# A pre-norm decoder block with a selective scan: softplus in one ScalarE function, scan batches written out, a ring of four weight pieces, twelve halved units a batch

## The chip, the cores and the metric

The kernel runs on one core of a Trainium2 chip. A core has five engines with instruction streams of their own: TensorE (PE; its weight loads are shown as PEld), VectorE (DVE), ScalarE (ACT), GpSimd (POOL) and SyncE (SP), which here only issues DMAs. They meet through semaphores. The metric is the device time of one execution in microseconds (us); the median of three runs of the kernel before is 833.73 us (833.02 to 834.58).

## What is computed

Input x has 8 batches of 112 rows of 512. Three blocks follow each other, each with a LayerNorm ahead and a residual behind:

```python
# 1. selective scan (d_inner 1024, 16 states, dt_rank 128)
proj = norm(x) @ W_in + b_in;  hidden, gate = split(proj)
conv = silu(causal_depthwise_conv(hidden, conv_w, conv_b))
dt_in, Bm, Cm = split(conv @ W_x)
delta = softplus(dt_in @ W_dt + b_dt)
h_t = exp(delta_t * A) * h_{t-1} + (delta_t * conv_t) * B_t;   y_t = sum_n(h_t * C_t)
x = x + ((y + conv * d_param) * silu(gate)) @ W_out + b_out
# 2. attention over 375 cached rows of ctx and the 112 new ones, one head of 512
x = x + softmax(q k^T / sqrt(512)) v @ wo^T
# 3. feed-forward 512 -> 2048 -> 512, weights rounded to -1, 0, 1 (scale: mean |w|),
#    activations rounded to 8 bits (scale: max |row|)
x = x + bitlinear(gelu(bitlinear(norm(x), w1)), w2)
```

## The kernel before

**The scan stage** takes up to about 514 us. A batch has 16 units (`UNITS`); a unit is two of the eight 128-channel tiles by four of the 16 states. Every engine runs `period(b, ...)` for each batch, which steps through 16 slots, and in a slot it does the units that are due by a lag (`LAGS`) and the pieces of the next batch that `SLOTS` puts there. So each engine's order is fixed by hand. For a unit ACT computes the decays (8 exponentials, line 1156) into a ring `dA` of `RA` = 4; DVE multiplies the inputs (line 1450) and scans (line 1467) into a ring `h` of 8; POOL multiplies by C (line 1025) and, in the units of `halved`, adds the two halves of the states (line 1029); PE sums the states into `yb` by matmuls with the identity (line 1293), four of them, or two for a halved unit; DVE gates a group of four units (line 1486).

In the same period the next batch is prepared in a ping-pong of PE and ACT: PE `project_hidden` (slot 0, line 1227), ACT `keep_hidden` (slot 2), PE `mix_taps` (slots 3 and 4, line 1244), ACT `keep_mixed` (slot 5, line 1074, in two halves), PE `project_gate` (6 and 7), ACT `silus` (8, lines 1087 and 1093), PE `project_x` (9), ACT `keep_xp` (10), PE `project_dt` (11), ACT `keep_z` (12, line 1118, in two halves). The output projection of the batch before (`project_out`, slots 13 and 14, line 1304) uses the bank that the first half of `keep_z` frees, and waits for it (`z_ready`).

Softplus is spread out: ACT `exp_of` (slot 12: Abs, Exp, Identity), DVE `softplus_sum` (14, line 1414), DVE `softplus_lost` (15, line 1421), ACT `ln_of` (15, line 1135), DVE `softplus` (slot 1 of the next period, line 1428). POOL waits for the three DVE steps and for `dtx` (line 1437) in `after_shared`. Batches 1 to 6 run in a hardware loop of three rounds with two periods each.

**The attention stage** follows a barrier. It takes the batches in four pairs; PE's order in `period(j, ...)` sets it, with the later half of pair j-1 woven into pair j. ACT, DVE and POOL prepare the feed-forward weights beside it: eight pieces of 1 MB (four of w1, four of w2) are loaded into two buffers `raw` so that ACT can add up their absolute values (`sum_abs`, line 339); PE totals them (line 715); then all eight are loaded a second time for DVE to round (`ternary`, 16 turns, lines 450 to 455), POOL stores each turn, and SP reads the two results back with a DMA transpose (lines 278 and 284).

**The feed-forward stage** takes seven tiles of 128 rows in `ffn_period`; DVE's chain (quantise a tile's input, rescale, quantise the hidden layer) runs through it. Its first five tiles' moments are taken before the last pair is done, the last two tiles' behind it.

## Time and profile before

| | |
|---|---|
| median of three runs | 833.73 us |
| profiled execution | 836.5 us, of which the span is 834.6 |
| scan stage, attention, feed-forward | 0 to 514, 515 to 751, 751 to 835 us |
| PE, DVE, ACT, POOL busy in the span | 84%, 73%, 67%, 45% |

The shares are averages over three stages with different limits. A row of the timeline is: start, duration, engine, line, operation, output<-input, shapes, count, and in brackets the engine's idle time before it with what ended that. A row of the windows is: span, then busy time of PE, PEld, DVE, ACT and POOL with instruction counts, the granted clock, the DMA share and GB/s. A row of the groups is: line, engine, operation, names, shapes, count, busy us and mean ns, idle time before and what ended it. One fp32 matmul of the kernel is two records of a PE row.

### The profile page before, as it was taken

How to read it: one execution, taken by the hardware profiler on the slowest of the kernel's cores; microseconds unless marked ns; L12 is line 12 of the kernel's file. 1: busy time of each engine (PE TensorE's matmuls, PEld its weight loads, DVE VectorE, ACT ScalarE, POOL GpSimd, SP SyncE). 2: the span in 40 equal slices, each digit the busy share in tenths (PEclk: the TensorE clock that was granted, in tenths of full speed). 3: DMA queues.
4: the chain of work that ended last, by engine and by line, in shares of the span. 5: the costliest groups of instructions: out<-in, count | busy, mean ns of one | idle time of the engine just before them, and what ended most of it. 6: DMA issues, size and time to landing. Idle time of an engine off the chain costs nothing. (4 is left out here: it accounts for less than half of the span.)

```text
span 834.6 us, 12409 instructions
## 1 busy us (share of the span) xinstructions
PE 703.7 (84%) x4248; PEld 586.4 (70%) x4248; DVE 610.9 (73%) x673; ACT 556.2 (67%) x1543; POOL 372.6 (45%) x242
## 2 busy tenths in 40 slices
PE   4888699998998999989984696859379989984995
PEld 4788598797896987978963465739349779652442
DVE  5559799999999999999999995150115654627883
ACT  2539999999999999999999762432201011117882
POOL 1317478689687786886877961000001201000000
PEclk9989799999999999999998698979769999898998
DMA  9820200302002003020027002952422495611001
GB/s 249 281 101 1 89 2 2 111 1 89 24 0 89 22 1 111 0 89 22 0 89 265 18 22 64 245 152 103 153 90 93 151 251 175 186 38 47 27 26 38
DMA packets 38068, 73.39 MB, mean 88 GB/s; under 512 B 19361, under 2 KB 20385, under 8 KB 35970
## 3 DMA queue, kind: packets, MB, share of 16 engines
q1 hardware_dynamic: 33410, 51.82, 19.8%
q0 software_dynamic: 4608, 20.97, 8.1%
q8 instruction: 23, 0.38, 0.2%
q14 instruction: 27, 0.22, 0.1%
HBM read 57.17 MB, written 11.42 MB: 82 GB/s over the span
## 5 line engine op out<-in xcount | busy, mean ns | idle before, releaser
L1025 POOL TENSOR_TENSOR h<-h,bc 128x896 f32<-128x896 f32 x126 | 263.4, 2090 | 131.2 <-DVE h L1467 72.5
L1156 ACT ACTIVATE dA<-dt,a_neg 128x111 f32<-128x111 f32 x1024 | 292.6, 376 | 9.0 <-DVE h L1467 7.9
L1467 DVE TENSOR_TENSOR_SCAN h<-dA,u 128x896 f32<-128x896 f32 x128 | 257.1, 2010 | 11.7 <-ACT dA L1156 11.7
L1293 PE MATMUL yb<-h,ident 128*128 128x224 f32 x736 | 168.2, 377 | 28.3 <-POOL h L1029 13.1
L1293 PEld LDWEIGHTS yb<-h,ident 128*128 128x128 f32 x736 | 142.8, 202 | 46.7 <-issue 15.4
L1450 DVE TENSOR_TENSOR u<-u,bc 128x896 f32<-128x896 f32 x128 | 140.5, 1098 | 4.9 <-DVE u L1437 1.3
L1227 PE MATMUL pre<-hT,w_in 128*128 (+1 forms) x960 | 113.1, 278 | 1.8 <-DMA w_in<-in_L_attn_W_in_dram 1.5
L1227 PEld LDWEIGHTS pre<-hT,w_in 128*128 128x128 f32 x960 | 112.8, 195 | 2.2 <-issue 1.6
L1029 POOL TENSOR_TENSOR h<-h 128x448 f32<-128x448 f32 x70 | 79.3, 1133 | 5.5
L1304 PE MATMUL pre<-w_out,ym 128*112 128x512 f32 x128 | 58.3, 597 | 8.1 <-ACT z L1118 7.2
L1244 PE MATMUL pre<-hid,diag 128*128 128x112 f32 x512 | 59.8, 276 | 3.0 <-ACT hid L1067 3.0
L1244 PEld LDWEIGHTS pre<-hid,diag 128*128 128x128 f32 x512 | 58.8, 192 | 4.7 <-ACT hid L1067 4.7
L305 POOL DMA_DIRECT2D raw<-in_L_ffn_w_dram x16 | 11.0, 686 | 97.9 <-ACT w2T L339 88.1
L316 POOL DMA_DIRECT2D t_dram<-tern x16 | 10.1, 628 | 91.5 <-DVE tern L455 91.5
L361 ACT ACTIVATE prob<-kb,nmx 112x487 f32<-112x487 f32 x8 | 5.3, 664 | 67.7 <-DVE nmx L489 67.7
L1304 PEld LDWEIGHTS pre<-w_out,ym 128*112 128x112 f32 x128 | 22.1, 178 | 34.8 <-issue 28.4
L628 PE MATMUL kb<-kvT,qT 128*112 128x375 f32 x64 | 23.2, 508 | 11.3 <-ACT kvT L355 10.4
L722 PE MATMUL kb<-woT,oT 128*112 128x512 f32 x64 | 32.7, 670 | 0.0
L750 PE MATMUL kb<-w2T,hqT 128*128 128x512 bf16 x112 | 28.1, 409 | 3.1 <-ACT hqT L431 3.1
L1257 PE MATMUL pre<-conv,w_x 128*128 128x112 f32 (+1 forms) x224 | 26.8, 278 | 2.0 <-ACT gate L1093 2.0
L1257 PEld LDWEIGHTS pre<-conv,w_x 128*128 128x128 f32 (+1 forms) x224 | 25.3, 157 | 3.3 <-issue 2.5
L628 PEld LDWEIGHTS kb<-kvT,qT 128*112 128x112 f32 x64 | 11.8, 188 | 21.0 <-ACT kvT L355 10.6
(177 smaller groups left out, 971.2 us busy)
## 6 DMA issues: line engine op xcount, KB each, us to landing
raw<-in_L_ffn_w_dram POOLq DMA_DIRECT2D x16, 1024.0 KB, 9.6
bc<-bc_dram SPq DMA_DIRECT2D x8, 1792.0 KB, 6.4
kv<-in_ctx_dram SPq DMA_DIRECT2D x6, 750.0 KB
w_in<-in_L_attn_W_in_dram SPq DMA_DIRECT2D x8, 512.0 KB, 6.6
t_dram<-tern POOLq DMA_DIRECT2D x16, 256.0 KB, 4.4
w_out<-in_L_attn_W_out_dram SPq DMA_DIRECT2D x1, 2048.0 KB, 13.9
x_dram<-x SPq DMA_DIRECT2D x8, 224.0 KB, 2.3
w_in<-x_dram SPq DMA_DIRECT2D x1, 1792.0 KB, 22.3
```

The source lines that it names most:

```text
L628: nc.tensor.matmul(bank[0:L, 0:S], qT[:, k, q, :], kvT[:, k, :], start=(k == 0), stop=(k == KD - 1))
L722: i = nc.tensor.matmul(bank[0:L, :], oT[:, k, q, :], woT[:, k, :], start=(k == 0), stop=(k == KD - 1))
L1025: i = nc.gpsimd.tensor_tensor(states, states, of_states(bc[p], 1, k), ALU.mult)
L1029: i = nc.gpsimd.tensor_tensor(states[:, :, 0:NU // 2, :], states[:, :, 0:NU // 2, :], states[:, :, NU // 2:NU, :], ALU.add)
L1156: i = nc.scalar.activation(dA[:, k % RA, (c * NU + n) * L + 1:(c * NU + n + 1) * L], dt[p][:, ct, 1:L], ACT.Exp, scale=a_neg[:, ct, state: ...
L1227: i = nc.tensor.matmul(dst[:, c * L:(c + 1) * L], w_in[:, k, (first + c) * P:(first + c + 1) * P], turned(b, k), start=(k == 0), stop=(k = ...
L1244: i = nc.tensor.matmul((pre1, pre0)[half][:, c * L:(c + 1) * L], diag[:, k, 4 * half + c, :], hid[:, 4 * half + c, k:k + L], start=(k == 0 ...
L1257: i = nc.tensor.matmul(pre1[0:m, lo:lo + L], w_x[:, c, first:first + m], conv[p][:, c, :], start=(c == 0), stop=(c == CT - 1))
L1293: i = nc.tensor.matmul(yb[g % 2][:, 0:NC * L].rearrange("p (c t) -> p c t", c=NC), ident[:, :], h[:, k % RH, :, n, :], start=False, skip_g ...
L1304: i = nc.tensor.matmul(pre0[0:L, :], y[p][:, c, :], w_out[:, c, :], start=(c == 0), stop=(c == CT - 1))
L1450: nc.vector.tensor_tensor(u[:, k % RU, 0:NC * NU * L].rearrange("p (c n t) -> p c n t", c=NC, n=NU), dtx.unsqueeze(2).broadcast_to([P, NC, ...
L1467: nc.vector.tensor_tensor_scan(states, dA[:, k % RA, :], u[:, k % RU, 0:NC * NU * L], 0.0, ALU.mult, ALU.add).then_inc(scan_done, 1)
```

## The change

Softplus becomes one ACT function that reads the projection's banks and writes the step; the three other ACT steps and the three DVE steps go. The hardware loop is written out. POOL halves 12 units of a batch instead of 9 (8, 10, 12 and 14 are new, 13 goes). In the tail, `raw` has four buffers: w1's pieces stay for rounding, so nothing is loaded twice; the loads begin once the rows `x2` have landed; scales, sums and turns move to other places; the first w2 piece follows the first turns; `xt` moves into freed room, the early tiles are three instead of five, the order of SP's DMAs changes, and the first feed-forward tiles move ahead in the last period.

```diff
-    z=12, parts=14, lost=15, res=15, last_res=11, sp=1,
-    kh=2, raw=5, silu=8, kx=10, el=12, ln=15,
-    halved=(0, 2, 3, 4, 6, 7, 11, 13, 15),
+    z=12, res=15, last_res=11,
+    kh=2, raw=5, silu=8, kx=10,
+    halved=(0, 2, 3, 4, 6, 7, 8, 10, 11, 12, 14, 15),
...
+    ABS_EARLY = ((), (2, 3), (4, 5), ())
+    ABS_LATE = ((0, 1), (), (6, 7), ())
+    TERN = {1: ((), (0, 1), (2, 3), (4, 5)), 2: ((6,), (7,), (), (8, 9, 10)), 3: ((11,), (12, 13), (14, 15), ())}
-    EARLY = (B - 2) * L // P
+    EARLY = (B - 4) * L // P
-        raw = [sb(f"raw{i}", [P, 4 * DM]) for i in range(2)]
+        raw = [sb(f"raw{i}", [P, 4 * DM]) for i in range(PIECES)]
-        xt = sb("xt", [P, NT, DM])
+        xt = room[:, 2 * KD * DM:2 * KD * DM + NT * DM].rearrange("p (n d) -> p n d", n=NT)
...  (SP)
-                for j in (1, 2):
-                    sp.wait_ge(oT_psum, 2 * j)
-                    load_kv(2 * j + 2)
-                    load_kv(2 * j + 3)
-                    store_rows(j - 1)
+                sp.wait_ge(oT_psum, 2)
+                load_kv(4)
+                load_kv(5)
+                store_rows(0)
                 for p in range(2):
                     sp.wait_ge(t_stored[p], 16 * TURNS // 4)
                 sp.dma_start(w1T[:, :, :], t1_dram, transpose=True).then_inc(w1T_in, 16)
-                store_rows(2)
-                sp.wait_ge(x2_stored, 48)
+                sp.wait_ge(oT_psum, 4)
+                load_kv(6)
+                load_kv(7)
+                store_rows(1)
+                sp.wait_ge(x2_stored, 32)
                 load_tiles(0, EARLY, 0)
...
                 sp.dma_start(w2T[:, :, :], t2_dram, transpose=True).then_inc(w2T_in, 16)
+                store_rows(2)
                 store_rows(3)
...  (POOL)
-                for i in range(2 * PIECES):
-                    due(pool, wabs_done, i - 1)
-                    load_piece(i, f1_in)
...
+                pool.wait_ge(xr_in, 16)
+                for i in range(PIECES):
+                    load_piece(i)
+                for i in range(PIECES):
+                    store_turn(2 * i)
+                    store_turn(2 * i + 1)
+                    load_piece(PIECES + i)
+                for t in range(TURNS // 2, TURNS):
+                    store_turn(t)
...  (ACT, attention period)
-                    if j == 0:
-                        sum_abs(0)
-                        sum_abs(1)
+                        for i in ABS_EARLY[j]:
+                            sum_abs(i)
...
-                        sum_abs(2)
                     if not this:
-                        ffn_rstd(act, 0, EARLY, 1)
+                        act_up(act, 0, 0)
...
                         keep_keys(2 * j + 1, (K[1], K[6], K[7], K[4]))
-                        if j == 1:
-                            for i in (5, 6, 7):
-                                sum_abs(i)
+                        for i in ABS_LATE[j]:
+                            sum_abs(i)
                         softmax(2 * j + 1, 1, K[5])
+                        if j == PAIRS - 1:
+                            ffn_rstd(act, 0, EARLY, 1)
...  (DVE, attention period)
                     if not this:
-                        ffn_moments(dve, 0, EARLY)
-                    ternaries(1, 2)
+                        dve_up(dve, 0, 0)
+                    if j == 1:
+                        scales(0)
+                    ternaries(1)
...
                     else:
-                        dve_up(dve, 0, 0)
-                    if j == 1:
-                        scales()
+                        dve_up(dve, 1, 1)
+                    if j == 2:
+                        scales(1)
+                    if j == PAIRS - 1:
+                        ffn_moments(dve, 0, EARLY)
...  (PE, attention period; ffn_moments of the late tiles moves behind quantise_hidden of tile 0)
+                def mean_of(w):
+                    pe.wait_ge(wabs_done, PIECES * (w + 1))
+                    for c in range(PIECES):
+                        m = nc.tensor.matmul(K[5][:, w:w + 1], ones[:, :], wsum[:, PIECES * w + c:PIECES * w + c + 1],
+                                             start=(c == 0), stop=(c == PIECES - 1))
+                    m.then_inc(wsum_psum, 1)
...
+                    if not this:
+                        pe_turn_rows(pe, 0)
+                    if j == 1:
+                        mean_of(0)
+                        pe.wait_ge(winv_step, 1)
                     if this:
                         pe.wait_ge(qT_ready, 2 * j + 2)
                         project((K[4], K[5]), wkn, qT, qkT_psum)
...
                         turn_keys(2 * j + 1, (K[1], K[6], K[7], K[4]))
                     else:
-                        pe_turn_rows(pe, 0)
-                    if j == 1:
-                        pe.wait_ge(wabs_done, 2 * PIECES)
...
+                        pe.wait_ge(w1T_in, 16)
+                        pe_up(pe, 0)
+                    if j == 2:
+                        mean_of(1)
...  (scan stage)
-                period(0, 0, False, True, True)
-                with eng.Fori(0, PAIRS - 1) as j:
-                    for i in (1, 2):
-                        period(2 * j + i, i % 2, True, True, True)
-                period(B - 1, 1, True, True, False)
-                period(B, 0, True, False, False)
+                for b in range(B + 1):
+                    period(b, b % 2, b > 0, b < B, b < B - 1)
...
-                        for slot, done in (("parts", sum_done), ("lost", lost_ready), ("sp", dt_ready)):
-                            if k == (at[slot] - C_LAG - 1) % UNITS:
-                                pool.wait_ge(done, b + 2)
...
+                    def steps_of(b, p):
+                        due(act, dtx_ready, GROUPS * (b - 1))
                         for half in range(2):
                             act.wait_ge(z_psum, 2 * b + half + 1)
                             for c in range(4):
                                 ct = 4 * half + c
-                                i = nc.scalar.activation(z[:, ct, :], (pre0, pre1)[half][:, c * L:(c + 1) * L],
-                                                         ACT.Identity, bias=vec[:, ct, BDT:BDT + 1])
+                                i = nc.scalar.activation(dt[p][:, ct, :], (pre0, pre1)[half][:, c * L:(c + 1) * L],
+                                                         ACT.Softplus, bias=vec[:, ct, BDT:BDT + 1])
                             i.then_inc(z_ready, 1)
...
                                 if s == at["z"]:
-                                    keep_z(b + 1)
-                                if s == at["el"]:
-                                    exp_of(b + 1, 1 - p)
-                                if s == at["ln"]:
-                                    ln_of(b + 1, 1 - p)
+                                    steps_of(b + 1, 1 - p)
...  (DVE: softplus_sum, softplus_lost, softplus and the first batch's z additions go)
```

## Rows read from the trace of the kernel before

**Rows 1.** Windows: one batch of the scan stage.

```profile
190.00:245.33 55.33, 52.15 (x351) 46.48 (x350) 54.43 (x45) 54.93 (x174) 43.43 (x26) 1.00 0.12 43
```

**Rows 2.** Timeline of ACT in that batch.

```profile
189.99 1.28 ACT L1087 ACT_TABLE_LOAD   x1
...
205.25 1.98 ACT L1118 ACTIVATE z<-pre,vec 128x112 f32<-128x112 f32 x8
...
210.10 2.32 ACT L1156 ACTIVATE dA<-dt,a_neg 128x111 f32<-128x111 f32 x8
...
217.44 1.28 ACT L1135 ACT_TABLE_LOAD   x1
218.74 0.95 ACT L1135 ACTIVATE hid<-dt 128x896 f32<-128x896 f32 x1
...
237.00 1.09 ACT L1074 ACTIVATE z<-pre,vec 128x112 f32<-128x112 f32 x4 [0.18 <-PE pre L1244]
...
245.32 1.28 ACT L1087 ACT_TABLE_LOAD   x1
```

**Rows 3.** Timeline of DVE: one group of four units in the last batch.

```profile
475.63 0.37 DVE L1437 TENSOR_TENSOR u<-dt,conv 128x224 f32<-128x224 f32 x1
...
488.43 0.38 DVE L1437 TENSOR_TENSOR u<-dt,conv 128x224 f32<-128x224 f32 x1
...
489.85 0.68 DVE L1494 TENSOR_TENSOR x<-pre,x 112x512 f32<-112x512 f32 x1
```

**Rows 4.** Timeline of PE in the batch of Rows 1.

```profile
206.34 3.69 PE L1304 MATMUL pre<-w_out,ym 128*112 128x512 f32 x8 [1.16 <-ACT z L1118]
...
214.06 3.19 PE L1293 MATMUL yb<-h,ident 128*128 128x224 f32 x16
...
228.81 3.83 PE L1244 MATMUL pre<-hid,diag 128*128 128x112 f32 x32 [0.63 <-ACT hid L1067]
...
233.24 3.72 PE L1244 MATMUL pre<-hid,diag 128*128 128x112 f32 x32
```

**Rows 5.** Groups by line of POOL, whole span.

```profile
L1025 POOL TENSOR_TENSOR h<-h,bc 128x896 f32<-128x896 f32 x126 | 263.4, 2090 | 131.2 <-DVE h L1467 72.5 <-DVE u L1437 31.1 <-DVE z L1414 19.6
L1029 POOL TENSOR_TENSOR h<-h 128x448 f32<-128x448 f32 x70 | 79.3, 1133 | 5.5
```

**Rows 6.** Timeline of PE ahead of the first batch.

```profile
43.95 0.98 PE L1220 MATMUL u<-ident,h 112*128 112x112 f32 x4 [3.09 <-DVE hT L1554]
```

**Rows 7.** Timeline of PE, attention: its waits and two output projections.

```profile
554.30 4.37 PE L628 MATMUL kb<-kvT,qT 128*112 128x375 f32 x8 [10.37 <-ACT kvT L355]
...
609.48 3.57 PE L715 MATMUL kb<-wsum,ones 128*128 128x1 f32 x16 [16.96 <-ACT w2T L339]
612.91 10.11 PE L722 MATMUL kb<-woT,oT 128*112 128x512 f32 x16
...
659.24 7.03 PE L722 MATMUL kb<-woT,oT 128*112 128x512 f32 x16
...
673.74 2.73 PE L613 MATMUL kb<-ident,kv 125*128 125x125 f32 x12 [4.16 <-DVE w_in L551]
...
742.35 8.52 PE L722 MATMUL kb<-woT,oT 128*112 128x512 f32 x16
```

**Rows 8.** Timeline of ACT, attention.

```profile
607.42 1.91 ACT L339 ACTIVATE w2T<-raw 128x2048 bf16<-128x2048 f32 x1 [9.78 <-DMA raw<-in_L_ffn_w_dram]
...
659.70 0.84 ACT L355 COPY kvT<-kb 128x375 f32<-128x375 f32 x2
```

**Rows 9.** Timeline of DVE, attention and the start of the feed-forward stage.

```profile
543.19 0.69 DVE L467 BATCH_NORM_STATS2 astats<-w_in 112x6 f32<-112x512 f32 x1 [4.37 <-DMA w_in<-x_dram]
...
671.47 0.69 DVE L455 TENSOR_SCALAR tern<-raw 128x1024 bf16<-128x1024 f32 x1 [4.72 <-DMA t_dram<-tern]
...
758.63 0.69 DVE L176 BATCH_NORM_STATS2 fstats<-xt 128x6 f32<-128x512 f32 x1 [4.42 <-DMA xt<-x_dram]
...
765.61 0.54 DVE L204 TENSOR_SCALAR hn<-xt,fmv,frstd 128x512 f32<-128x512 f32 x1
```

More of the change, by code:

```diff
@@ L117, in tail_blocks @@
         wv_psum, wo_psum, wvT_ready, woT_ready = sem("wv_psum"), sem("wo_psum"), sem("wvT_ready"), sem("woT_ready")
-        f1_in, f2_in, t_stored = ([sem(f"{n}{i}") for i in range(2)] for n in ("f1_in", "f2_in", "t_stored"))
+        f_in = [sem(f"f_in{i}") for i in range(PIECES)]
+        t_stored = [sem(f"t_stored{i}") for i in range(2)]
         wabs_done, wsum_psum, winv_step = sem("wabs_done"), sem("wsum_psum"), sem("winv_step")
@@ L446, in ternary @@
                     weight = i // PIECES
-                    src = raw[i % 2][:, 2 * DM * half:2 * DM * (half + 1)]
+                    src = raw[i % PIECES][:, 2 * DM * half:2 * DM * (half + 1)]
                     if half == 0:
-                        dve.wait_ge(f2_in[i % 2], 16 * (i // 2) + 16)
+                        dve.wait_ge(f_in[i % PIECES], 16 * weight + 16)
                     nc.vector.tensor_scalar(src, src, winv[:, weight:weight + 1], -1.0, ALU.mult, ALU.max).then_inc(tern_step, 1)
@@ L491, in period, with ternaries @@
                 def period(j, this, late):
-                    def ternaries(first, n):
-                        if this and j >= 2:
-                            for t in range(8 * (j - 2) + first, 8 * (j - 2) + first + n):
+                    def ternaries(place):
+                        if j in TERN:
+                            for t in TERN[j][place]:
                                 ternary(t)
@@ L1117, in keep_z @@
                                 ct = 4 * half + c
-                                i = nc.scalar.activation(z[:, ct, :], (pre0, pre1)[half][:, c * L:(c + 1) * L],
-                                                         ACT.Identity, bias=vec[:, ct, BDT:BDT + 1])
+                                i = nc.scalar.activation(dt[p][:, ct, :], (pre0, pre1)[half][:, c * L:(c + 1) * L],
+                                                         ACT.Softplus, bias=vec[:, ct, BDT:BDT + 1])
                             i.then_inc(z_ready, 1)
-                    def exp_of(b, p):
-                        act.wait_ge(z_ready, 2 * b + 2)
-                        nc.scalar.activation(e, z[:, :, :], ACT.Abs).then_inc(abs_done, 1)
-                        act.wait_ge(abs_done, b + 1)
-                        nc.scalar.activation(e, e, ACT.Exp, scale=-1.0).then_inc(exp_done, 1)
-                        act.wait_ge(exp_done, b + 1)
-                        due(act, dtx_ready, GROUPS * (b - 1))
-                        due(act, dA_ready, UNITS * (b - 1))
-                        nc.scalar.activation(dt[p][:, :, :], e, ACT.Identity, bias=1.0).then_inc(one_done, 1)
-                    def ln_of(b, p):
-                        act.wait_ge(one_done, b + 1)
-                        act.wait_ge(sum_done, b + 1)
-                        nc.scalar.activation(e, dt[p][:, :, :], ACT.Ln).then_inc(ln_done, 1)
                     def skip_term(b, p, g):
@@ L1497, in period @@
                         for s in range(UNITS):
-                            if this and s == at["sp"]:
-                                softplus(b, p)
-                            if more and s == at["parts"]:
-                                softplus_sum(b + 1)
-                            if more and s == at["lost"]:
-                                softplus_lost(b + 1, 1 - p)
                             unit = unit_at(b, p, s, INPUT_LAG, late, this)
@@ L1544, in _ @@
                     normalise(1, B - 1, 2)
-                    dve.wait_ge(conv_ready, 1)
-                    for half in range(2):
-                        dve.wait_ge(z_psum, half + 1)
-                        nc.vector.tensor_tensor(z[:, 4 * half:4 * half + 4, :], quad((pre0, pre1)[half], None),
-                                                vec[:, 4 * half:4 * half + 4, BDT:BDT + 1].broadcast_to([P, 4, L]), ALU.add)\
-                            .then_inc(z_ready, 1)
                     def keep_hT(b):
```

96 lines of the change are left out of this document (28 added, 68 removed).

## The prediction, written before the change was run

> **What bounds the kernel now.** I read the windows stage by stage first, because the shares of the whole span mix three stages. In one batch of the scan stage [rows 1] the reader is to see that nobody is free: in 55.33 us ACT is busy 54.93, DVE 54.43, PE 52.15, only POOL at 43.43. The period is the distance of two table loads for Silu, 245.32 - 189.99 = 55.33 [rows 2]. So what a change brings here is not what it takes from one engine; it is read from the ring of work that closes in one batch. I looked for rings in the timelines of ACT and PE: where does each wait for the other? PE starts the output projection at 206.34 after a wait for the first half of ACT's z; ACT starts the second half of `keep_mixed` at 237.00 after a wait for PE's taps [rows 4, 2]. Both hand-overs are tight, and they form a ring: z half, output projection, hidden projection, taps (PE), keep_mixed, Silu, copies, z half (ACT). In the attention stage I read PE's waits in order of time: it is the engine that works nearly all the time there, so its waits are the loss: 10.37, 16.96 and 4.16 us [rows 7]. The feed-forward stage is a chain of DVE that the change leaves as it is.
>
> **The scan stage.** *Steps removed.* The eight Identity calls of z (1.98 us) become eight Softplus calls of the same shape with the same kind of bias; I cost them alike. Abs, Exp, Identity lie between 207.23 and 210.10, 2.87 us, and Ln takes 0.95 [rows 2]: ACT loses 3.8 us a batch. Ln's pair of table loads becomes Softplus's pair. DVE loses three steps. What is left on it is seen in the last batch, where no softplus runs: a group of four units takes 488.43 - 475.63 = 12.80 us, so a batch 51.2, and the residual adds 0.6 [rows 3]: a floor of 51.8. ACT's floor is 54.9 - 3.8 = 51.1. POOL gets three more halvings of 1.133 us: 43.43 + 3.4 = 46.8 [rows 1, 5]. PE loses three times two matmuls, 12 records at 3.19/16 = 0.20 us: 2.4, so 49.8 [rows 4].
>
> *The ring.* By busy time the batch would fall to 51.8. But the ring does not lose what the engines lose. Its PE part now runs from 206.34 to 236.96 (233.24 + 3.72), 30.6 us, with 0.6 of waiting in it: 30.0 [rows 4]. On it lie the sums of units 7 to 13; of these 8, 10 and 12 get halved and 13 loses its halving, net 8 records, 1.6 us: 28.4. Its ACT part runs from 237.00 to the end of the first four z calls one period later, 205.25 + 0.99 + 55.33 = 261.57: 24.6 [rows 2]. None of the removed ACT steps lies in it: they all stood behind the first half of z. And Softplus's table load now comes ahead of that half, 1.28 us, where Identity needed none. So 28.4 + 24.6 + 1.3 + 0.1 for the hand-over = 54.4 us a batch, only 1.0 less than now. ACT's and DVE's savings turn into waits: ACT at `keep_mixed` or for scans, DVE for decays or for the output projection ahead of the residual.
>
> The load is not in the trace for Softplus; its bounds are 0 (if it shared Exp's table) and 1.28 (what Silu and Ln each pay here). I take 1.28, because both other functions that follow Exp pay it. Ln starts 1.30 us after its load started (217.44 to 218.74), so the load costs its own length and no more [rows 2]. The Trainium skill (ScalarE: Activation LUTs, What ACT_TABLE_LOAD costs) counts about 1.38 us of drain on top of each load, 2.66 in all; the sum by that would have 55.8 for the ring, a rival below.
>
> *Three pieces outside the ring.* Ahead of the first batch PE waits 3.09 us for DVE, which then does softplus in the middle of the `hT` copies [rows 6]; those steps go, and the chain behind it (gates, hidden projection, first decays) moves up: 2.9. Six rings (batches 1 to 6) at 1.0: 6. In the last stretch, once ACT has no next batch, DVE runs alone and the floor counts: it saves 55.3 - 51.8 = 3.5, less some 1.5 that it hangs further behind ACT by then: 2. Together 11 us, bounds 6 (the ring gains nothing) and 27 (the ring holds nothing up: six times 3.5, and the rest).
>
> *Costed at nothing:* the loop written out. All that ACT is idle in a looped batch is 55.33 - 54.93 = 0.40 us [rows 1]; a branch cannot cost more per batch, and DVE's steps in the last batch, which is straight-line code already, follow without holes [rows 3]. POOL's extra adds are hidden as long as 46.8 plus its waits stays under 54.4; that cover is 7.6 us.
>
> **The tail, along PE.** (a) The 10.37 us wait at 554.30 ends with ACT, which first had to wait for DVE's statistics, and DVE waited 4.37 for the rows `x2`, whose load shared the DMA engines with weight pieces; then ACT did a sum of absolute values (1.91 and a readout, 2.1) ahead of the softmax [rows 7 to 9]. POOL's loads now start behind x2 and the sum moves behind the keys: 4.37 + 2.0 = 6.4 gone, 4 us of wait left.
>
> (b) The 16.96 us wait at 609.48 is for the eighth sum, held up by a load that could only be issued once its buffer was free (ACT waits 9.78 for it) [rows 7, 8]. Now only w1's four sums are needed in pair 1; they are done in pair 0 and right after qT. Gone: 16.96, and half of the 3.57 for totalling (leaving 1.2 with w1's half at the full clock, and 0.3 until DVE has read it), and the output projection behind it, 10.11 us at the lower clock after a long wait, goes back to 7.03. 16.96 + 3.57 - 1.5 + 3.1 = 22.1.
>
> (c) New: in pair 2 `mean_of(1)` stands ahead of the output projection. PE gets there at the place of 659.24, while ACT ends the keys at 660.54 (659.70 + 0.84) and only then does sums 6 and 7, 2 x 2.1 [rows 7, 8]. So PE waits 664.7 - 659.2 = 5.5, then 1.2 for the total, and perhaps loses the clock for a while; between 0 and 3.1 for that, I take 1. Cost 7.7. Behind PE's wait nothing else is late: DVE's scale, norm and three turns fit under the projection.
>
> (d) The 4.16 at 673.74 comes from DVE, which waited 4.72 for a store to free `tern` [rows 7, 9]. In the new order a turn and the next in the same half are apart by a PE block of some 6 us, except the triple 8, 9, 10: 4.2 gone, and about 1 more, as the keys behind it run at the full clock. w1T's transpose is issued early in pair 2 and blocks SP's queue ahead of key rows 6 and 7; pair 3 needs these some 20 us later.
>
> (e) In the last period the first tile's quantisation moves ahead of the projection that starts at 742.35 and lasts 8.52 [rows 7], and tile 0's hidden quantisation (5.1) fits under the reload of x2. The projection itself goes to some 7, so x2 is whole 1.9 earlier if nothing else holds it. That reload is four tiles instead of two (I put 1.7 more on it), then four moments follow at about 0.9 (of the 6.98 us between 758.63 and 765.61 two moments are 1.9 and the quantisation 5.1). 758.63 - 1.9 + 1.7 + 3.7 = 762.1 against 765.61 [rows 9]: 3.5.
>
> Sum: -6.4 - 22.1 + 7.7 - 5.2 - 3.5 = -29.5. Bounds: -20 if turns and stores block DVE again or the pieces land late, -35 if the clock holds and PE does not wait in (c).
>
> **Total.** -11 - 29.5 = -40.5. The sum is made against the profiled execution, 836.5 us (span 834.6); that is 2.8 above the median, 833.73. I take the difference over to the median: 793.
>
> **Rivals.**
> - *The ring does not hold:* scan stage at DVE's floor, 51.8. Six times 2.6 more: 777. For it: the busy times. Against it: both hand-overs wait now. Chance 0.15.
> - *The tail gives only 20:* late pieces, turns that wait for stores as at 671.47 [rows 9], low clock. 802. Chance 0.16.
> - *No table load for Softplus:* 6 x 1.28 better, 785. Chance 0.04.
> - *A table load stops ACT for longer than its record:* if ACT stood still after Softplus's load for as long as the load itself, 1.28, each ring would be that much longer: 6 x 1.28, 801. Ln's 1.30 from load to function speaks against it [rows 2]. Chance 0.02. By the drain that the page named above counts it would be 6 x 1.38, 801 too, an estimate from that page.
> - *POOL becomes the bound.* If all its waits of now, 55.33 - 43.43 = 11.9, stay, a batch takes 46.8 + 11.9 = 58.7 [rows 1]: 4.3 more than forecast, six times, 819. Against it: most of these waits are for DVE's scans and softplus, which go or shrink. Chance 0.04.
> - *Slower than before: the turns.* Turns 2 to 15 each write one of two buffers; if every one waits 4.72 for its store as the one at 671.47 does [rows 9], DVE stands in PE's way 14 times, 66 us, 859. It decides from 41/14 = 2.9 us a turn on. Now one turn of 16 waits so. Chance 0.03.
> - *The order does not change what PE waits for* (the gain is hidden, no change): 0.01.
>
> My forecast, 793, has 0.55; its own range is 786 to 800. Eight in ten needs the rivals at 785, 801 and 802 and most of that at 777: 778 to 804. Faster by over 0.2% (1.7 us, about what a measurement of this kernel can tell from no change) 0.96, same 0.01, slower 0.03.
>
> **What would show it.** Right: a period between Silu's loads of 54.2 to 54.8; ACT with waits of 0.5 us and more at line 1074, or for scans, in each batch; DVE's share of a batch falling to 95%; a load of 1.28 ahead of Softplus; PE's wait at the second total about 5 us and none at the first; L628's wait near 4. Wrong: a period under 53, or over 55.3, PE waiting at the second total for a DMA, DVE waiting for stores, or a period in which POOL never waits.

## The result and the profile after

The changed kernel takes 799.44 us (median of four runs, 795.92 to 800.15) beside 833.38 for the kernel before: a ratio of 0.959 (95% interval 0.955 to 0.963). That is 6.4 us above the forecast of 793, at the upper end of its own range. The profiled execution took 799.71 us, span 797.8, against 836.5 and 834.6 before.

First the batch, in the windows view (span, then busy time of PE, PEld, DVE, ACT, POOL; behind the counts the granted clock): two batches of the changed kernel, from Silu load to Silu load; they answer to [rows 1].

```profile
236.10:290.48 54.38, 51.49 (x338) 45.77 (x337) 51.34 (x42) 51.57 (x170) 46.61 (x29) 0.97 0.12 44
290.48:346.55 56.07, 51.54 (x338) 44.75 (x337) 51.33 (x42) 51.74 (x169) 46.61 (x29) 0.97 0.12 42
```

Nobody is the bound by busy time: in 54.4 us ACT works 51.6, PE 51.5, DVE 51.3 and POOL 46.6. The five periods between the loads are 54.37, 54.38, 54.38, 56.07 and 54.37, where 55.33 stood before. Where the time goes is seen in ACT's timeline of one batch, which answers to [rows 2]:

```profile
197.10 1.28 ACT L1120 ACT_TABLE_LOAD   x1
198.40 2.06 ACT L1120 ACTIVATE dt<-pre,vec 128x112 f32<-128x112 f32 x8
...
222.90 2.33 ACT L1143 ACTIVATE dA<-dt,a_neg 128x111 f32<-128x111 f32 x8 [1.00 <-DVE h L1430]
...
227.78 1.09 ACT L1076 ACTIVATE z<-pre,vec 128x112 f32<-128x112 f32 x4 [1.59 <-PE pre L1226]
...
236.10 1.28 ACT L1089 ACT_TABLE_LOAD   x1
```

Softplus now has its load, 1.28, ahead of it. ACT waits 1.59 us for the taps at line 1076, the hand-over that was already tight. The other hand-over is in PE's timeline: the output projection (line 1286) in four batches, the second half of the taps (line 1226), and `project_dt` (line 1261) ahead of two of the projections. It answers to [rows 4]:

```profile
199.54 3.69 PE L1286 MATMUL pre<-w_out,ym 128*112 128x512 f32 x8 [0.98 <-ACT dt L1120]
...
224.03 3.72 PE L1226 MATMUL pre<-hid,diag 128*128 128x112 f32 x32
...
247.00 3.15 PE L1261 MATMUL pre<-dtin,w_dt 128*128 128x112 f32 x16 [1.46 <-ACT bcT L1111]
...
253.91 3.69 PE L1286 MATMUL pre<-w_out,ym 128*112 128x512 f32 x8 [0.97 <-ACT dt L1120]
...
301.38 2.01 PE L1261 MATMUL pre<-dtin,w_dt 128*128 128x112 f32 x16 [1.46 <-ACT bcT L1111]
...
308.29 5.38 PE L1286 MATMUL pre<-w_out,ym 128*112 128x512 f32 x8 [2.61 <-ACT dt L1120]
...
364.37 3.69 PE L1286 MATMUL pre<-w_out,ym 128*112 128x512 f32 x8 [2.62 <-ACT dt L1120]
```

At 199.54 PE starts the projection the moment that z's first half is there (0.98 of waiting). At 308.29 it has waited 2.61 for the same, and the same eight records take 5.38 instead of 3.69, at a granted clock of 0.68. That is the batch of 56.07. Three of the other batches meet the lower clock too, but earlier: at 247.00 `project_dt` takes 3.15 at a clock of 0.60 (3.58 and 3.36 in the two batches before), where 2.01 would do, and PE then waits 0.97 for z instead of 2.6. So it is lost in time that PE would have waited anyway, and the period stays at 54.4, although the clock of the whole batch is 0.97 there as well. In the last of the five batches both run at 1.00. DVE, in its own timeline, waits in each batch for that projection, where it never waited before:

```profile
207.45 0.69 DVE L1457 TENSOR_TENSOR x<-pre,x 112x512 f32<-112x512 f32 x1 [2.48 <-PE pre L1286]
```

Now the two traces laid side by side, in the forecast's own pieces. The first three end at the first Silu load (77.61 before and 72.15 now), at the last one (411.31 and 400.92) and at PE's first work in the tail (515.41 and 507.88). Those of the tail end at the second half of the scores (558.50, 625.38 and 668.63 before, 544.39, 590.47 and 643.51 now), at the start of pair 3 (673.74 and 644.30) and at the third tile (765.61 and 728.96).

| piece | forecast | measured |
|---|---|---|
| ahead of the first batch | -2.9 | -5.5 |
| six batches | -6 | -4.9 |
| last stretch of the scan stage | -2 | +2.9 |
| tail (a): pair 0 | -6.4 | -6.6 |
| (b): pair 1 | -22.1 | -20.8 |
| (c): pair 2 | +7.7 | +9.8 |
| (d): up to pair 3 | -4.2 | -4.3 |
| rest of (d), and (e): up to the third tile | -4.5 | -7.2 |
| rest of the feed-forward stage | 0 | -0.2 |
| sum | -40.4 | -36.8 |

The last stretch, in DVE's timeline (residual adds of line 1457, halves taken by DVE, line 1439):

```profile
428.11 0.69 DVE L1457 TENSOR_TENSOR x<-pre,x 112x512 f32<-112x512 f32 x1 [3.94 <-PE pre L1286]
...
479.91 0.68 DVE L1457 TENSOR_TENSOR x<-pre,x 112x512 f32<-112x512 f32 x1
...
490.23 0.62 DVE L1439 TENSOR_TENSOR h<-h 128x448 f32<-128x448 f32 x1
...
496.92 1.43 DVE L1439 TENSOR_TENSOR h<-h 128x448 f32<-128x448 f32 x1
...
505.98 0.69 DVE L1457 TENSOR_TENSOR x<-pre,x 112x512 f32<-112x512 f32 x1 [4.28 <-PE pre L1286]
```

And the tail, along PE's timeline; the rows answer to those of [rows 7], in their order:

```profile
539.26 5.34 PE L641 MATMUL kb<-kvT,qT 128*112 128x375 f32 x8 [3.78 <-ACT kvT L360]
...
563.05 0.96 PE L635 MATMUL kb<-wsum,ones 128*128 128x1 f32 x8
564.27 6.32 PE L626 MATMUL kb<-qT,w_in 128*128 128x224 f32 x32 [0.25 <-DVE wscale L461]
...
629.67 1.86 PE L635 MATMUL kb<-wsum,ones 128*128 128x1 f32 x8 [5.18 <-ACT w2T L344]
631.39 9.76 PE L735 MATMUL kb<-woT,oT 128*112 128x512 f32 x16
...
644.30 1.45 PE L618 MATMUL kb<-ident,kv 125*128 125x125 f32 x12
...
699.35 0.39 PE L242 MATMUL kb<-identb,xq 128*128 128x128 bf16 x4
...
709.14 7.03 PE L735 MATMUL kb<-woT,oT 128*112 128x512 f32 x16
```

Pair 0's wait is 3.78 now. The first total (line 635) waits for nothing. The second waits 5.18 and runs slow (1.86 at a granted clock of 0.50, where the first took 0.96 at 1.00), and so does the output projection behind it: 9.76, at 0.73. Pair 3 starts without a wait (644.30). The last projection is back at 7.03 and the first tile is turned ahead of it without a wait (699.35).

### The profile page after: what moved, and what is told of

It is laid out like the page before. It is cut to its first block and busy times, and to the rows that moved or that the text cites. A ratio compares the mean times of both kernels' runs of the same rounds, so it can differ in the third digit from the quotient of the medians.

```text
span 797.8 us, 11428 instructions
## 1 busy us (share of the span) xinstructions
PE 688.6 (86%) x4148; PEld 567.2 (71%) x4148; DVE 585.9 (73%) x649; ACT 529.3 (66%) x1518; POOL 394.7 (49%) x259
## 5 line engine op out<-in xcount | busy, mean ns | idle before, releaser
L1275 PE MATMUL yb<-h,ident 128*128 128x224 f32 x636 | 151.9, 385 | 32.7 <-POOL h L1031 22.6
L1275 PEld LDWEIGHTS yb<-h,ident 128*128 128x128 f32 x636 | 125.2, 207 | 52.2 <-POOL h L1031 19.2
L1209 PE MATMUL pre<-hT,w_in 128*128 128x112 f32 x960 | 113.6, 279 | 1.6 <-DMA w_in<-in_L_attn_W_in_dram 1.3
L1031 POOL TENSOR_TENSOR h<-h 128x448 f32<-128x448 f32 x95 | 108.4, 1141 | 7.5
L1286 PE MATMUL pre<-w_out,ym 128*112 128x512 f32 x128 | 63.7, 644 | 10.8 <-ACT dt L1120 10.8
L1286 PEld LDWEIGHTS pre<-w_out,ym 128*112 128x112 f32 x128 | 24.2, 194 | 41.0 <-issue 27.2
L735 PE MATMUL kb<-woT,oT 128*112 128x512 f32 x64 | 30.9, 639 | 0.0
L1239 PE MATMUL pre<-conv,w_x 128*128 128x112 f32 (+1 forms) x224 | 27.2, 280 | 2.1 <-ACT gate L1095 2.0
L1261 PE MATMUL pre<-dtin,w_dt 128*128 128x112 f32 x128 | 20.1, 324 | 9.8 <-ACT bcT L1111 9.8
L1261 PEld LDWEIGHTS pre<-dtin,w_dt 128*128 128x128 f32 x128 | 18.7, 232 | 12.2 <-issue 12.2
```

The lines of the kernel that those rows point to most:

```text
L735: i = nc.tensor.matmul(bank[0:L, :], oT[:, k, q, :], woT[:, k, :], start=(k == 0), stop=(k == KD - 1))
L1031: i = nc.gpsimd.tensor_tensor(states[:, :, 0:NU // 2, :], states[:, :, 0:NU // 2, :], states[:, :, NU // 2:NU, :], ALU.add)
L1209: i = nc.tensor.matmul(dst[:, c * L:(c + 1) * L], w_in[:, k, (first + c) * P:(first + c + 1) * P], turned(b, k), start=(k == 0), stop=(k = ...
L1239: i = nc.tensor.matmul(pre1[0:m, lo:lo + L], w_x[:, c, first:first + m], conv[p][:, c, :], start=(c == 0), stop=(c == CT - 1))
L1275: i = nc.tensor.matmul(yb[g % 2][:, 0:NC * L].rearrange("p (c t) -> p c t", c=NC), ident[:, :], h[:, k % RH, :, n, :], start=False, skip_g ...
L1286: i = nc.tensor.matmul(pre0[0:L, :], y[p][:, c, :], w_out[:, c, :], start=(c == 0), stop=(c == CT - 1))
```

## Experiments

**Which ring holds the batch?** In r1 ACT's wait on the ring was filled with work, in r2 DVE's wait beside it.

```diff
-    kh=2, raw=5, silu=8, kx=10,
+    kh=2, raw=6, silu=8, kx=10,
```

> The changed kernel with one number changed: ScalarE reads out the taps (keep_mixed) one slot later, behind the skip term and the decays of one more unit. Theory (the batch is the ring z half, output projection, hidden projection, taps, keep_mixed, Silu, z half: 54.4 us, with the 1.59 us wait of keep_mixed for the taps in it): the 2.8 us of decays and skip term are done inside that wait, the wait goes, the period between Silu's loads falls by about 1.6 to 52.8, where the residual's wait on VectorE is the next ring; 799.4 - 7 x 1.6 = 788. Rival (VectorE's 51.4 us of work and its 2.5 us wait at the residual set the batch): the period stays at 54.4, time 799.

Measured (r1): 798.79 us (798.19 to 798.89), no gain, periods of 54.02 to 54.97. The time missed the theory, but the trace shows what happened. ACT's timeline, then PE's at the output projection:

```profile
223.57 2.34 ACT L1143 ACTIVATE dA<-dt,a_neg 128x111 f32<-128x111 f32 x8 [1.01 <-DVE h L1430]
...
229.17 2.02 ACT L1076 ACTIVATE z<-pre,vec 128x112 f32<-128x112 f32 x8
```

```profile
253.49 5.33 PE L1286 MATMUL pre<-w_out,ym 128*112 128x512 f32 x8 [2.62 <-ACT dt L1120]
```

The wait for the taps is gone, as expected (the readout at 229.17 has none; 2.8 us of decays and skip term stand ahead of it now). ACT waits for DVE's scans instead (1.01 here, 2.5 in the whole batch), and DVE for the output projection, which comes after a wait of 2.62 and is slow in all batches but the first: 5.06 to 5.38 instead of 3.69. So a second ring stands right behind the first: z, projection, residual, scans, decays, z. In the one batch with the fast projection its period is 54.02, in the others 54.70 to 54.97.

```diff
-                            if late and s == at["res" if this else "last_res"]:
+                            if late and not this and s == at["last_res"]:
                                 residual(b - 1)
...
                                 scan(*unit)
+                            if late and this and s == at["res"]:
+                                residual(b - 1)
```

> The changed kernel with VectorE's residual add one step later in the batch, behind the scan that it now stands ahead of (2.0 us). Rival (VectorE's wait of 2.5 us at the residual sets the batch): 2.0 us of the wait are filled, the period falls from 54.4 to 52.4, time about 786. Theory (the ring of TensorE and ScalarE sets it, VectorE only follows): the period stays at 54.4 +- 0.2, the 2 us turn up in another wait of VectorE, time 799 +- 2, perhaps 1 to 2 less in the last stretch where VectorE waits 3.94 at the residual.

Measured (r2): 797.68 us, four periods of 54.39 and one of 56.09. ACT's timeline, then DVE's:

```profile
229.24 1.09 ACT L1076 ACTIVATE z<-pre,vec 128x112 f32<-128x112 f32 x4 [2.76 <-PE pre L1226]
```

```profile
205.60 2.02 DVE L1430 TENSOR_TENSOR_SCAN h<-dA,u 128x896 f32<-128x896 f32 x1 [1.25 <-ACT dA L1143]
208.91 0.69 DVE L1457 TENSOR_TENSOR x<-pre,x 112x512 f32<-112x512 f32 x1 [1.29 <-PE pre L1286]
```

DVE's wait at the residual halves, from 2.48 to 1.29, a new one for decays appears, and ACT's wait for the taps grows from 1.59 to 2.76. The period does not move: with the residual out of the way the first ring holds the batch alone, at the forecast's 54.4. The rival, DVE's wait as the bound, falls.

Both edits, r1's and r2's, together (r5):

> The edits of r1_mixed_later and r2_residual_later together; alone neither changed the period (54.7 and 54.4). Theory (two rings of nearly the same length: z, output projection, taps, keep_mixed, and z, output projection, residual, scans, decays; either holds the batch when the other is eased): together they bring what neither brings alone, a period of 52.7 to 53.3 (54.7 less the 2.0 of the scan that no longer waits for the residual, as far as the next bound, VectorE's 51.9, lets it), time 799 - 7 x 1.6 = 788 (785 to 791). Rival (a third thing sets 54.4, such as GpSimd or TensorE's clock): period stays at 54.4 or more, time 796 to 800.

Measured (r5): 790.94 us (789.25 to 794.86). The windows of two of its batches:

```profile
182.00:236.08 54.08, 51.04 (x338) 44.91 (x337) 51.24 (x42) 51.52 (x170) 46.60 (x29) 0.97 0.12 43
236.08:288.45 52.37, 49.33 (x338) 44.36 (x337) 51.24 (x42) 51.51 (x169) 46.63 (x29) 1.00 0.13 45
```

Two edits that bring 0.7 and 1.8 us alone bring 8.5 together. The periods are 52.37, 54.08, 52.37, 54.06 and 54.07: either 0.6 above DVE's floor of 51.8, or 1.70 more, and the granted clock says which. In the batches of 52.37 the projection's first half takes 3.69, in the others 5.38, behind the same wait of 2.6 us.

```diff
-    ... dtp=11, out=(13, 14), last_out=(0, 7),
+    ... dtp=11, out=(14, 14), last_out=(0, 7),
-    kh=2, raw=5, silu=8, kx=10,
+    kh=2, raw=6, silu=8, kx=10,
```

> The edit of r1_mixed_later, and both halves of the output projection in slot 14 in place of 13 and 14, so that the sums of slot 13 (4 records, 0.8 us) stand ahead of it, where TensorE waits 2.62 us for z, and not inside it. Theory (in r1 the ring through the residual holds the batch, and 1.7 us of it is the projection's first half at the lower clock, 5.38 in place of 3.69, behind that wait): the residual is released 0.8 us earlier, period 53.9; if the projection's first half also goes back to 3.7, 52.9 (VectorE's floor 51.9); time 785 to 794. Rival (the residual does not matter): period 54.7, time 799.

Measured (r6): 796.54 us, above the expected range; periods 53.26, 52.62, 54.34, 54.32, 54.32. The first two have the fast projection (both halves together 7.12 and 7.03), the three behind them the slow one (8.09 to 8.66): these are 0.4 to 0.6 better than r1's 54.70 to 54.97, not 0.8. The residual matters, and the clock takes it back.

**What does Softplus's table load cost?**

```diff
-                                                         ACT.Softplus, bias=vec[:, ct, BDT:BDT + 1])
+                                                         ACT.Abs, bias=vec[:, ct, BDT:BDT + 1])
```

> The changed kernel with Abs in the place of Softplus, which leaves the softplus out of the computation: the same eight instructions, but no table load ahead of them and none behind. Theory: one load of 1.28 lies on the ring ahead of the first half of z, and it costs its record and no more: period 54.4 - 1.28 = 53.1, time 799.4 - 8 x 1.28 = 789. If a load stopped ScalarE for another 1.38 us of draining, 2.66 would go from the ring and the period would fall to VectorE's floor, 51.8 to 52.2, time 780 to 782.

Measured (r3, which leaves the softplus out): 786.38 us; periods 53.14, 52.92, 53.14, 52.92, 53.11. One of them in the windows view:

```profile
177.93:230.85 52.92, 49.85 (x339) 44.22 (x337) 51.34 (x42) 48.90 (x168) 46.62 (x29) 1.00 0.12 44
```

Of the two loads that go, one lies on the ring, and the ring loses 1.24 to 1.46: the load's own length and little more. ACT still waits 1.59 for the taps, so it is the same ring that holds the batch. ACT's work falls from 51.57 to 48.90, by the two loads of 1.28 and 0.1 (Abs takes 1.98, Softplus 2.06). The total falls by 13, more than 8 x 1.28 = 10: in this trace no batch has the slow projection, where that of the changed kernel has two (5.38 at 308.29 and 5.16 at 418.72). The Trainium skill (ScalarE: Activation LUTs, What ACT_TABLE_LOAD costs) counts a drain of some 1.4 us on top of each load; by that, an estimate, the period would have gone to DVE's floor, 51.8. The measurement decides: here a load costs little more than its record.

**The halves and the softplus, each without the other.** First the new softplus with the old halves (r4):

```diff
-    halved=(0, 2, 3, 4, 6, 7, 8, 10, 11, 12, 14, 15),
+    halved=(0, 2, 3, 4, 6, 7, 11, 13, 15),
```

> The changed kernel with the nine halved units of before (0, 2, 3, 4, 6, 7, 11, 13, 15) in place of twelve. Theory: the ring gets 8 matmul records of 0.2 us back between z and the taps, so the period is 54.4 + 1.6 = 56.0, longer than the 55.33 of the kernel before although ScalarE and VectorE have less to do; time 799.4 + 7 x 1.6 = 810. Rival (the steps that ScalarE and VectorE lost bring the gain, GpSimd's halves only help TensorE, which has time to spare): period 54.4 or less, since GpSimd has 3.4 us less to do; time 796 to 800.

Measured (r4): 809.42 us. Two of its batches:

```profile
186.23:243.81 57.58, 53.51 (x351) 47.09 (x349) 51.63 (x42) 51.68 (x169) 43.35 (x26) 0.97 0.12 41
243.81:299.70 55.89, 51.82 (x351) 46.56 (x349) 51.63 (x42) 51.50 (x169) 43.39 (x26) 1.00 0.11 42
```

With the clock at 1.00 the period is 55.89, near the theory's 56.0; in the four other batches the slow projection makes it 57.6. ACT works 51.6 us and DVE 51.6 in a batch longer than that of the kernel before. So the work taken off ACT and DVE is worth nothing while the ring keeps its sums.

The other way round, the kernel before with its batches written out and the twelve halves (r9):

```diff
-    halved=(0, 2, 3, 4, 6, 7, 11, 13, 15),
+    halved=(0, 2, 3, 4, 6, 7, 8, 10, 11, 12, 14, 15),
...
-                with eng.Fori(0, PAIRS - 1) as j:
...
+                for b in range(B + 1):
+                    period(b, b % 2, b > 0, b < B, b < B - 1)
```

> The kernel before with two parts of the change to the scan stage and without the third: the batches written out and the twelve halved units, but the old softplus of Abs, Exp, Ln and three steps of VectorE. Theory: the eight records that leave the ring do not help, because ScalarE has 54.93 us of work in a batch of 55.33; written-out batches bring nothing; period 54.9 to 55.3, time 831 to 834. Rival (loop or halves carry the gain of the scan stage themselves): period 54.4 or less, time 827 or less.

Measured (r9): 845.66 us, ratio 1.015 (1.012 to 1.018): slower than the kernel before, which neither theory had. Periods 56.12, 57.72, 56.11, 59.12, 56.10. PE's timeline at the first half of the taps, in the first and the fourth of them:

```profile
174.13 3.83 PE L1240 MATMUL pre<-hid,diag 128*128 128x112 f32 x32 [1.65 <-ACT hid L1063]
...
344.08 6.82 PE L1240 MATMUL pre<-hid,diag 128*128 128x112 f32 x32 [1.66 <-ACT hid L1063]
```

The units that PE no longer sums in full ahead of the taps (8, 10 and 12) bring nothing, since the taps wait for ACT's copy `keep_hidden`, which comes no earlier, because ACT is full (54.97 of 56.1): 0.63 of waiting in [rows 4], 1.65 here. What counts on this third ring is between the two halves of the taps: unit 13, which lost its halving, 0.8 us more (1.69 for 0.94), and that is the step from 55.33 to 56.12. ACT's wait for the second half of the taps grows by nearly as much, from the 0.18 of [rows 2] to 0.93, and it has no other between one `keep_mixed` and the next. So this ring of `keep_hidden`, taps and ACT's own work is the one that held the kernel before, too; the forecast's ring had 0.6 us to spare there. The longer batches lose another 1.6 to 3.0 to the clock: the taps take 6.82 at a granted clock of 0.54, where 3.83 at 1.00 would do. Halves and written-out batches without the softplus cost 11 us, the softplus without halves leaves a batch 0.6 or more longer than before, both together save 1.0 a batch. What the written-out batches do by themselves was not tried.

**The tail.**

```diff
-    ABS_EARLY = ((), (2, 3), (4, 5), ())
-    ABS_LATE = ((0, 1), (), (6, 7), ())
+    ABS_EARLY = ((), (2, 3), (4, 5, 6), ())
+    ABS_LATE = ((0, 1), (), (), ())
...
                         nc.scalar.copy(oT[:, 0:2, :, :], pairs_of(K[2])).then_inc(oT_ready, 1)
+                    if j == 2:
+                        sum_abs(7)
```

> The changed kernel with ScalarE's last two sums of absolute values put into its waits in pair 2: the seventh behind qT, the eighth behind oT, not both behind the keys. Theory (step c of the forecast: TensorE's 5.18 us wait at the second total, the total at the lower clock, 1.86, and the output projection behind it at the lower clock, 9.76 in place of 7.03): all of it goes, 5.2 + 0.8 + 2.7 = 8.7 us; time 799.4 - 8.7 = 791 (790 to 793). Rival (VectorE's three turns and the rows x2 behind the scale hold pair 3 anyway, or the eighth piece lands late): gain under 4 us, time 796 or more.

Measured (r7): 788.2 us (785.97 to 791.51). PE's timeline, then DVE's:

```profile
619.35 0.95 PE L637 MATMUL kb<-wsum,ones 128*128 128x1 f32 x8
620.16 7.10 PE L737 MATMUL kb<-woT,oT 128*112 128x512 f32 x16
...
631.81 1.47 PE L620 MATMUL kb<-ident,kv 125*128 125x125 f32 x12 [1.23 <-DVE w_in L558]
```

```profile
629.54 0.69 DVE L458 TENSOR_SCALAR tern<-raw 128x1024 bf16<-128x1024 f32 x1 [2.17 <-DMA t_dram<-tern]
```

Wait, slow total and slow projection are gone: 0.95 and 7.10. Not all of it is kept: a turn of DVE waits 2.17 for a store, and pair 3 starts 1.23 late. From the end of the scan stage (the last residual, 505.98 and 502.65) to pair 3 it is 138.3 in the changed kernel and 129.2 here: 9.2 less, near the theory's 8.7, and from there to the end another 1.2. The time came out below the expected range: the medians differ by 11.2. In the trace, the fastest of its four executions, the scan stage ends 3.3 earlier as well, with one slow projection fewer in its batches (5.15 at 199.10 alone).

The changed tail behind the old scan stage (r10): the kernel before, with the whole of `tail_blocks` as the change leaves it.

```diff
-        raw = [sb(f"raw{i}", [P, 4 * DM]) for i in range(2)]
+        raw = [sb(f"raw{i}", [P, 4 * DM]) for i in range(PIECES)]
...
+                    if j == 2:
+                        mean_of(1)
...
```

> The kernel before with the changed attention and feed-forward stages and the old scan stage. Theory (the two halves of the forecast add up: scan stage and tail share no wait): the 29.3 us that the two traces differ by behind the scan stage, 833.5 - 29.3 = 804 (802 to 806). Rival (part of the tail's gain comes from the scan stage that ends earlier or otherwise): 810 or more.

Measured (r10): 808.93 us (808.04 to 809.39), between the theory's range and the rival's. In the trace the tail is as short as it should be: from the last residual to the end 290.6 us, where the kernel before takes 321.1 and the changed one 291.8. But the scan stage of this execution ends 2.0 later, mostly since the first weights landed later (ACT's first wait for a load, 9.63 instead of 8.26, and others), and the traced execution of before lies at the upper end of its kind (836.5; eleven timed beside this run took 829.96 to 835.8). In r9's trace the same old tail takes only 316.4. A difference between two traces takes that with it; a difference between medians does not. By medians the tail brings 25.8, and the changes to the scan stage 9.5 more (808.93 to 799.44). None of these 9.5 come without the halves: r4, with the new softplus and the written-out batches but the old halves, takes 809.42, no less than r10.

**The end of the scan stage.** In the last batch POOL leaves unit 14 whole (r8):

```diff
+            def whole(b, k):
+                return isinstance(b, int) and b == B - 1 and k == 14
...
-                        if k in HALVED:
+                        if k in HALVED and not whole(b, k):
...
-                        terms = NU // 2 if k in HALVED or taken(b, k) else NU
+                        terms = NU // 2 if (k in HALVED and not whole(b, k)) or taken(b, k) else NU
```

> The changed kernel, but in the last batch GpSimd does not halve unit 14 (TensorE adds four terms for it, as before the change). Theory (the end of the scan stage is lost to GpSimd's halving of unit 14, 1.85 us, which TensorE waits for and which slows VectorE's add of unit 15 from 0.62 to 1.43): from the end of the last scan to the last residual 8.0 us as before the change in place of 10.3, so 2 us less, time 797. Rival (TensorE's lower clock there, 0.42 us for a record of a sum, eats it: 8 records where there were 4): no change, 799.

Measured (r8): 798.26 us (796.05 to 800.36), which takes in both cases. The trace tells more, in DVE's timeline:

```profile
496.57 0.62 DVE L1443 TENSOR_TENSOR h<-h 128x448 f32<-128x448 f32 x1
...
504.31 0.69 DVE L1461 TENSOR_TENSOR x<-pre,x 112x512 f32<-112x512 f32 x1 [3.40 <-PE pre L1290]
```

The add of unit 15 takes 0.62 when POOL does not halve beside it, 1.43 when it does. From residual 7 to the last one it is 26.1 in the changed kernel, 24.7 here and 23.6 before: 1.3 of the 2.5 lost there is unit 14's halving. The rest is PE at the lower clock (these sums and the projection behind them take 4.85 and 3.99 at granted clocks of 0.50 and 0.90; before, 4.22 and 3.60 at 0.60 and 1.00).

**Put together.** r11 has the edits of r5, r7 and r8; r12 adds one line to them.

> The edits of r5_both_later, r7_sums_earlier and r8_unit14_whole together. Theory (three separate places: rings of the batch, second total, end of the scan stage; they add up): 790.9 - (8.7 to 11.2) - 1.2 = 779 to 781. Rival (TensorE's clock gives part of it back): 783 to 788.

> As r11_combined, but units 4 and 6 are no longer halved: their sums stand just ahead of the output projection, off both rings, and give TensorE 1.6 us more to do where it waits 2.6 us for z (in r5 three batches of five lost 1.70 there to the lower clock: 5.38 in place of 3.69). If a shorter wait keeps the clock: period 52.4 in all batches, 5 to 6 us less than r11, 774 to 776. If not, as r11, 779 to 781; if the sums turn out to lie on a ring: 52.4 + 0.4 to 1.6 and 783 or more.

```diff
-    halved=(0, 2, 3, 4, 6, 7, 8, 10, 11, 12, 14, 15),
+    halved=(0, 2, 3, 7, 8, 10, 11, 12, 14, 15),
```

Measured: r11 781.34 us (780.79 to 783.08), just above the theory's 779 to 781, with three slow projections in five. r12 775.15 us (770.86 to 777.21), ratio to the kernel before 0.928 (0.925 to 0.931), the best kernel of this study. Two of r12's batches in the windows view, and its output projection in PE's timeline:

```profile
180.44:232.82 52.38, 50.62 (x346) 45.97 (x345) 51.25 (x42) 51.52 (x169) 44.46 (x27) 1.00 0.13 45
232.82:285.19 52.37, 50.61 (x346) 45.97 (x345) 51.23 (x42) 51.51 (x169) 44.48 (x27) 1.00 0.12 45
```

```profile
251.41 3.69 PE L1292 MATMUL pre<-w_out,ym 128*112 128x512 f32 x8 [1.76 <-ACT dt L1126]
```

All five periods are 52.36 to 52.38, the clock stays at 1.00, PE works 50.6 us a batch instead of 49.3, and waits 1.76 for z instead of 2.62. The wait of 0.41 that r11 has ahead of `project_dt` is gone as well. That POOL has two halvings less to do is not what helps: r11's two fast batches take 52.34 and 52.36, no more than r12's.

## Why the prediction was right, and where it was not

- *What bounds the batch* was right: the ring of PE and ACT at 54.4 (forecast 54.4; measured 54.37 in four of five batches), not busy time. It closes without a hole: PE's part runs from 199.54 to 227.75, 28.2 us (forecast 28.4), ACT's from 227.78 to the next projection at 253.91, 26.1 (forecast 26.0 with load and hand-over). r2 and r4 bear it out. Its three parts hold too: no ACT step that went lay on it (r4), Softplus's load costs 1.24 to 1.46 on it (r3), the sums 1.5 (r4, 55.89 at the full clock). What the forecast did not see is how close the next rings stand (r1, r5), and that one of them held the kernel before (r9).
- *Six batches, -6*: -4.9. The first of the six gave 1.9 (57.06 before, 55.20 now), four gave 1.0 each, and the period of 56.07 lost 0.7, as the clock took 1.7 there. The forecast counted each matmul at the full clock, as in [rows 1], and left the new waits of PE out of it.
- *Ahead of the first batch, -2.9*: mis-sized by half; it is -5.5. PE's timeline there:

```profile
40.87 0.57 PE L1202 MATMUL u<-ident,h 112*128 112x112 f32 x4 [0.28 <-DVE hT L1505]
41.28 7.31 PE L1209 MATMUL yb<-hT,w_in 128*128 128x112 f32 x64
```

The wait of 3.09 at [rows 6] is 0.28, as forecast. But behind that wait the gates ran slow before (9.32 us at a granted clock of 0.77), and now take 7.31 at 1.00: 2.0 more. The transposes between them take 0.57 for 0.98. Executions differ here, too: the first Silu load comes at 72.2 in this trace and at 72.4 to 73.6 in r2, r7 and r8, whose code is the same up to there.
- *The last stretch, -2*, is the step that failed: +2.9. It took DVE's floor for the whole stretch. Yet from the last Silu load to the residual of batch 6 PE, z and the projection still set the time, and there stands Softplus's load with no shorter sums to pay for it, and a slow projection (5.16 at 418.72; DVE waits 3.94 at 428.11): 27.2 us from that load to that residual, where the kernel before takes 25.6, so 1.6 later, not earlier. With the fast projection, in r7's trace, it is 25.7; without the load as well, in r3's, 24.3. Then one batch without softplus steps gains 1.1 and not 3.5, as only one of the three steps stood behind that residual. And the end loses 2.5 to unit 14's halving and the clock (r8).
- *Tail, -29.5*: -29.3 between these two traces, but by errors that cancel, and 25.8 by r10's medians. That the sum came so near is luck. (a) and (d) came as forecast. (b) lost 1.2 to waits for the softmax and its copies (0.68 and 0.49). (c) was right on the wait (5.5 forecast, 5.18 measured), but of its "between 0 and 3.1" for the clock, taken as 1, the projection lost 2.7, and the total took 1.86 for 1.2; r7 got it back. (e) was too small: it missed a wait of PE for the first tile's quantisation (3.92 us ahead of the projection at 742.35 of [rows 7]) that went as well. Its reload came as reckoned; DVE's timeline, which answers to [rows 9]:

```profile
725.31 0.69 DVE L182 BATCH_NORM_STATS2 fstats<-w_in 128x6 f32<-128x512 f32 x1 [3.19 <-DMA w_in<-x_dram]
...
728.96 0.52 DVE L210 TENSOR_SCALAR hn<-w_in,fmv,frstd 128x512 f32<-128x512 f32 x1
```

From the end of x2 to the first moment it is 8.35 with four tiles, 6.96 with two: 1.4 for a forecast 1.7.
- *From the trace to the median*: the sum gives 836.5 - 40.5 = 796.0 for a traced execution; 799.71 was measured. Taking the traced execution's 2.8 above the median over to the changed kernel was wrong: its trace lies at its median, and a part of what made that of before long was in its tail (321.1, beside 316.4 in r9). Of the 6.4 us, 3.7 are the sum and most of the rest this step.
- *Rivals*: the ring that does not hold (777) and POOL as the bound (819) did not come; POOL still waits for DVE in each batch. The load of 1.28 ahead of Softplus rules out 785. In the changed kernel no turn waits for a store, in r7 one does. The 801 of a table load that stops ACT for longer and the tail's 802 were near the time for the wrong reasons: r3 shows that a load costs little more than its record, and the tail gave over 25, not 20.

## What to carry to other kernels

Look for the rings of work that close in one round, list all that lie within a microsecond or two of the longest, and ask of each removed or added step on which of them it lies: here the halves cost time without the softplus, the softplus brought nothing without the halves, and two edits that brought 0.7 and 1.8 us alone brought 8.5 together. Count what an engine does behind each wait that the change makes or removes, not the wait alone: TensorE's slow matmuls added 2.0 us to a wait of 3.09 and 3.6 to one of 5.18. Set a sum against the execution that it was read from, and expect the next execution at its own median.

## What was not expected of the hardware

TensorE with more to do made the kernel faster. r12 gives it eight records more in each batch than r11, and takes 6.2 us less. With a wait of 2.6 us ahead of the output projection its eight records took 3.69 in some batches and 5.38 in others of the same trace (in the changed kernel a granted clock of 1.00 at 364.37 and 0.68 at 308.29: part of the projection at 1.2 GHz instead of 2.4); with 1.76 they took 3.69 in every batch. The Trainium skill (TensorE: Matmul & The Clock Gate, HAM oscillation — how this bites in real kernels) tells of a loop whose wait for a DMA in each round lets the clock fall, and advises to do more of its matmuls before it waits. r12 agrees, with 1.70 us for each of the three batches that r11 loses. But r12 also takes away the 0.41 ahead of `project_dt`, and no run shortens one of the two waits alone; which of them kept the clock up is not shown. Nor is it shown why the same wait of 2.6 is harmless in one batch and not in the next, or why the clock fell at `project_dt` in three batches of the changed kernel, behind a wait of 1.46 that left it up in the two others.

DVE and POOL slow each other in one place: an add of 448 elements by DVE takes 0.62 alone and 1.43 beside POOL's halving, which itself takes 1.85 instead of 1.13 (r8 and the changed kernel). DVE's scans beside POOL's multiplications keep their 2.01, and its multiplications of 896 elements their 1.10.
